# Fourth layer of a conv and attention stack on one core: the place of the rotary turning in VectorE's order

## What was changed

In a chunk with s % 4 == 1 VectorE turns q and k of the next image ahead of the maximum of that chunk. Before, it did so behind the maximum, the reciprocal of the chunk before and, where they stand there, the row logits. Nothing else is changed: the same instructions run with the same waits and signals.

```diff
                     k, s = cur
                     m, u, b = 8 * k + s, s % 2, 2 * k + s // 4
                     more = not isinstance(b, int) or b + 1 < B
+                    if more and s % 4 == 1:
+                        l3_rotary(b + 1)
                     dve.wait_ge(l3["sc"], L2_END["sc"] + m + 1)
                     dve.tensor_reduce(mx3[:, u, :], ps[:, 2 * u:2 * u + 2, :].rearrange("p a (h k) -> p (a h) k", k=HW), AX.X,
                                       ALU.max, negate=True).then_inc(l3["mx"], 1)
@@
                     dve.reciprocal(rc3[:, u, :], sm3[:, u, :]).then_inc(l3["rc"], 1)
                 if at[3] is not None:
                     row_logits(1, at)
-                if cur is not None and s % 4 == 1 and more:
-                    l3_rotary(b + 1)
                 if row_tile(at[9]) is not None:
                     row_stats(1, row_tile(at[9]), l3["t4"])
                 if at[3] is None:
```

## The program it belongs to

```python
b, n, H, DH = 16, 256, 8, 16
q = x @ Wq.T
k, v = split(x @ Wkv.T, 2)
q, k, v = to_heads(q), to_heads(k), to_heads(v)
q = q * cos + rotate_half(q) * sin          # the turning
k = k * cos + rotate_half(k) * sin
dots = einsum('bhid,bhjd->bhij', q, k) * DH ** -0.5
dots = einsum('bhij,gh->bgij', dots, Wpre)
attn = softmax(dots, axis=-1)
attn = einsum('bhij,gh->bgij', attn, Wpost)
out = einsum('bhij,bhjd->bhid', attn, v)
t = t + out.reshape(b, n, H * DH) @ Wo.T + bo
```

## Where the time went without the edit

| what | value |
|---|---|
| median of 3 runs | 1171.17 us (1167.64 to 1172.1) |
| profiled execution, its time | 1169.31 us |
| profiled execution, span | 1167.5 us |
| busy over the span: PE, DVE, ACT, POOL | 866.0, 728.8, 626.6, 550.1 us |
| fourth layer's maxima (L1512), first and last start | 738.1 and 1067.3 us |
| 903 to 944 us: PE, DVE, ACT, POOL busy | 36.64, 26.43, 21.07, 23.92 of 41 us |
| 903 to 944 us: granted TensorE clock | 1.00 |

### Profiler output for the unedited kernel

One profiled execution on the slowest core, in us unless ns is written; L12 is line 12 of the kernel. 1 busy time (PEld: TensorE's weight loads), 2 busy tenths in 40 slices (PEclk: granted clock), 3 DMA queues, 4 the chain that ended last, 5 costly groups with the idle time before them and its releaser, 6 DMA issues. The chain is left out here.

```text
span 1167.5 us, 22927 instructions
## 1 busy us (share of the span) xinstructions
PE 866.0 (74%) x7344; PEld 661.8 (57%) x7344; DVE 728.8 (62%) x1640; ACT 626.6 (54%) x1934; POOL 550.1 (47%) x594
## 2 busy tenths in 40 slices
PE   4778876994999999993007662899898999999417
PEld 2555555773666666662004541777777777777313
DVE  6999983775577777775930001576666666655675
ACT  4899984773787777782002121455555555545100
POOL 4888881565122222221026874566566565554101
PEclk9999997997799999996557776899999999999557
DMA  8600000000000000004012336000000000000202
GB/s 272 170 0 0 0 2 1 1 1 1 1 1 2 0 0 0 0 2 139 5 30 59 55 42 145 18 2 2 1 1 0 0 0 0 1 2 1 72 1 77
DMA packets 44275, 32.25 MB, mean 28 GB/s; under 512 B 2902, under 2 KB 41078, under 8 KB 44214
## 3 DMA queue, kind: packets, MB, share of 16 engines
q1 hardware_dynamic: 38311, 27.00, 7.9%
q0 software_dynamic: 5808, 4.46, 2.8%
q10 hardware_dynamic: 96, 0.03, 0.0%
HBM read 18.56 MB, written 12.86 MB: 27 GB/s over the span
## 5 line engine op out<-in xcount | busy, mean ns | idle before, releaser
L1011 ACT ACTIVATE arena<-ps,arena 128x256 f32<-128x256 f32 x256 | 117.7, 472 | 26.2 <-PE ps L2036 19.8
L2036 PEld LDWEIGHTS ps<-arena 128*128 128x128 f32 x1024 | 120.8, 192 | 15.1 <-issue 12.3
L2036 PE MATMUL ps<-arena 128*128 128x128 f32 x1024 | 128.6, 279 | 0.6 <-DVE wdn L1532 0.6
L2008 PE MATMUL ps<-arena,wdn 128*128 128x256 f32 x512 | 123.1, 384 | 2.3 <-POOL wdn L674 2.3
L928 ACT ACTIVATE arena<-ps,arena 128x256 f32<-128x256 f32 x256 | 118.0, 484 | 4.1 <-DVE arena L1297 3.5
L697 POOL TENSOR_TENSOR arena<-wpost,arena 128x512 f32<-128x512 f32 x64 | 66.5, 1040 | 107.0 <-DVE arena L1517 107.0
L1512 DVE TENSOR_REDUCE arena<-ps 128x4 f32<-128x1024 f32 x64 | 78.2, 1222 | 50.4 <-PE ps L2008 50.4
L2008 PEld LDWEIGHTS ps<-arena,wdn 128*128 128x128 f32 x512 | 94.6, 193 | 13.9 <-POOL wdn L674 2.8
L1297 DVE TENSOR_REDUCE arena<-ps 128x4 f32<-128x1024 f32 x64 | 78.1, 1221 | 16.8 <-PE ps L1865 16.5
L1002 ACT ACTIVATE wdn<-ps 128x512 f32<-128x512 f32 x64 | 38.2, 597 | 81.9 <-PE ps L2036 81.8
L590 POOL TENSOR_TENSOR big<-ra,const 128x128 f32 (+1 forms) x64 | 31.0, 484 | 104.3 <-DVE ra L1266 104.3
(11 more groups left out here) (307 smaller groups left out, 2189.6 us busy)
## 6 DMA issues: line engine op xcount, KB each, us to landing
rows_d<-big SPq DMA_DIRECT2D x2, 2048.0 KB, 8.7
big<-sums_d SPq DMA_DIRECT2D x4, 768.0 KB, 8.8
big<-in_x SPq DMA_DIRECT2D x4, 512.0 KB, 8.5
sums_d<-wdn SPq DMA_DIRECT2D x1, 2048.0 KB, 10.5
sums_d<-tt SPq DMA_DIRECT2D x1, 2048.0 KB, 15.6
out<-wdn SPq DMA_DIRECT2D x8, 256.0 KB, 2.1
arena<-in_wup SPq DMA_DIRECT2D x8, 170.5 KB, 2.4
wdn<-in_wdn SPq DMA_DIRECT2D x1, 1360.0 KB
```

What stands on the lines that cost most here:

```text
L1011: act.activation(p3[:, u, h, :], ps[:, 2 * u + h // 2, (h % 2) * HW:(h % 2 + 1) * HW], ACT.Exp, bias=mx3[:, u, h:h + 1], accum_out=sm3[:, ...
L2008: ins = pe.matmul(ps[:, 2 * u + t // 2, (t % 2) * HW:(t % 2 + 1) * HW], qx3[:, bu, 4 * c4 + t, :, :].rearrange("p h q -> p (h q)"), qk3[:, ...
L2036: pe.matmul(ps[:, 4 + kt, t * P:(t + 1) * P], p3[:, pc % 2, t, kt * P:kt * P + P], mix3[:, pc % 2, t, :], start=True, stop=True).then_inc( ...
```

## A guess before measuring

The prediction took TensorE to set the pace in the fourth layer's attention, busy 36.64 of 41 us, losing time only in waits. Its terms, -11.4 - 2 + 1 = -12.4 us, gave 1158.8 us, between 1154 and 1166.

## On the chip

Run time went down by 1.6%.

| | before | after |
|---|---|---|
| median | 1171.63 us (4 runs, 1167.64 to 1172.21) | 1151.09 us (4 runs, 1150.46 to 1153.09) |
| span of the profiled execution | 1167.5 us | 1149.0 us |

The changed kernel is faster: the ratio is 0.9835, 95% interval 0.9814 to 0.9857, which is 16.8 to 21.8 us of 1171.63. The forecast was 1158.8 us, 1154 to 1166.

The account below looks back on a forecast made before the run.

Parts of the forecast that it names:

- stall before the projection: Fourth layer's attention: output projection waits for the q and k shuffle's PSUM bank, 0.88 us in 13 waits; goes whole, -11.4 us.
- row transpose waiting for the normalised row: Fourth layer's attention: VectorE's chunk moves forward, so most of the row transpose's 2.4 us wait goes, -2 us.
- first two images: Fourth layer's attention: with no projection to wait, the late maximum may cost 1 us there.
- the way to the other side that was named: Chain maximum, exponential, reciprocal, mixing weights sets the pace: up to 0.9 us more in 15 images, 1184 us; slower 0.04.
- the late exponentials: ScalarE's exponentials start 0.1 to 0.8 us later; TensorE needs them two chunks on, about 7 us away, so unaffected.
- The rival that VectorE's shortened chunk is the cause as a whole: Experiments' rival: VectorE's chunk sets the pace; its idle time was filled and work behind the turning came earlier; no chance given.

## Looking back

### Why the prediction was wrong in size

Main cause of the measured outcome: TensorE sets the pace in this attention, and it stalled in the second chunk of 13 images before the output projection, because VectorE's shuffle of the next image's q and k still had to read the bank that the projection writes. With the turning at the head of the chunk the stall is gone. Chunks with a projection and a turning became 1.13 us shorter on average, 14.7 us in 13 images. With the stall alone put back, through another wait and with VectorE's new order kept, those chunks grew by 14.4 us and the kernel took 1160.41 us, against 1151.09 without it and 1170 to 1172 before.

Point by point, the terms in the fourth layer's attention as the prediction had them and as the traces have them, by distances between the score starts of the chunks:

| term | forecast | measured |
|---|---|---|
| stall before the projection, 13 images | -11.4 us | -14.7 us |
| row transpose waiting for the normalised row | -2 | -4.5 |
| first two images | +1 | -1.3 |
| waits in the first and third chunk of every second image, net | 0 | +3.1 |
| sum | -12.4 | -17.4 |

- That TensorE sets the pace, and that the stall goes whole: right. The maximum became 0.60 us later behind its scores (0.7 to 1.4 us was said) and the exponentials 0.15 us (0.1 to 0.8 us); that this chain sets the pace and makes the kernel slower, the way to the other side that was named, fell.
- The step that failed first is the size of the stall. The prediction took the wait row, 11.4 us or 0.88 us each. The row counts only the gap in front of the projection. Before: mixing starts 907.10, its modelled end is 909.05, the projection starts 909.90 after 0.85 us. After: mixing starts 899.55 and the projection at 901.34, 0.16 us ahead of the mixing's modelled end at 901.50. So from start to start it was 2.80 us and is 1.79 us, 1.01 us less, of which the wait row holds 0.85. And the projection's own row is 0.39 us instead of 0.49. Together 0.85 + 0.16 + 0.10 = 1.11 us, which is the 5.28 less 4.17 us from one chunk's scores to the next one's. The effect also shows in the 4.3 us of busy time that TensorE lost with no matmul removed.
- The Trainium skill, TensorE: Matmul & The Clock Gate, Single matmul latency, puts the part of a single bf16 matmul that does not depend on its columns at about 166 ns at the higher clock. Under Step-by-step: what each phase is for, it says that in a back-to-back stream the drain of one matmul overlaps the fill of the next. The 0.16 us of overlap here is of that size, but it is counted from a modelled end; what is measured is the 1.01 us between starts.
- The second term had the same fault and another. 2.4 us in 7 waits is what the PE row of the row transpose shows, but from chunk start to chunk start each such wait cost 0.64 us in the third chunk of every second image: 0.45 us before the transpose (2.18 us behind the scores, 1.73 after) and 0.19 us until the next matmuls (0.39 and 0.21). PEld, the weight load, had its own waits there, which the sum left out; waits view of the kernel before:

```profile
PEld ps L1804 <- DVE ra L1266: 3.8, 8, 0.7
```

With only the sine product moved behind the row work, and the projection's stall untouched, the kernel took 1163.39 us, 6.7 us below the kernel before run beside it. By the traces that is the 4.5 us of this term, the 1.3 us of the next, and 0.24 us in the third chunk of most of the other images, where the row was late too. The same chunk that cost 0.64 us more takes 6.69 us before and 6.05 both in that kernel and in the changed one.
- The third term had the wrong sign. In the second image TensorE's product with the values waited 1.3 us for VectorE's copy of bank 5, which stood behind the turning. With the turning ahead it does not wait, and what the late maximum may cost the first images is 0.1 us at most.
- The prediction said that nothing of the late exponentials reaches TensorE, which needs them two chunks on, and it had no term for what a TensorE that is no longer stalled meets next. Both missed. In the third chunk of every second image TensorE reaches the product with the values before ScalarE has copied bank 6, a copy that stands behind the exponentials in ScalarE's order, and sits idle there: 2.2 us in 5 waits, 0.46 us in the typical one. With only the cosine product and the shuffle at the head (the kernel took 1149.05 us) the exponentials are not late, and it still sits idle 0.31 us there. So about 0.15 us of it is the late maximum, and the rest is TensorE being early. With the stall put back the chunk is 0.53 us shorter than in the changed kernel and the wait is gone. Against the kernel before, the chunk is only 0.29 us longer, since that one lost 0.24 us there to the late row. In the first chunk of the same images the normalised row is late, since VectorE's instruction meets GpSimd's product:

Timeline of the kernel after:

```profile
892.49 1.05 POOL L674 TENSOR_TENSOR wdn<-arena,wpre 128x512 f32<-128x512 f32 x1
892.53 1.09 DVE L1266 TENSOR_SCALAR ra<-tt,rmv,rrs 128x128 f32 x1
```

The kernel before, the same place:

```profile
900.03 1.05 POOL L674 TENSOR_TENSOR wdn<-arena,wpre 128x512 f32<-128x512 f32 x1
...
900.46 0.71 DVE L1266 TENSOR_SCALAR ra<-tt,rmv,rrs 128x128 f32 x1
```

Its end, 893.62 and 901.17 us, follows the end of GpSimd's product (893.54 and 901.08) by 0.08 to 0.09 us in both, and the instruction takes 0.34 us at the median over the whole kernel. GpSimd's product starts 0.74 us behind the chunk's scores after the change (892.49 less 891.75) and 0.36 us before it (900.03 less 899.67), and the row transpose follows the row in both; this costs the chunk 0.37 us. With the stall put back, and with the sine product moved alone, this loss does not appear (5.65 and 5.69 us, 6.08 in the changed kernel, 5.71 before).

- All waits of these two chunks together are 4.3 us in the changed kernel: putting 14.4 us of stall back made the stretch only 10.1 us longer. The 3.1 us of the table are what is left of them against the kernel before.
- The rival that VectorE's shortened chunk is the cause as a whole fell. It keeps a part: the 6.7 us that came with the projection's stall untouched.
- Left open: about 1 us of the span's 18.5 lies outside the stretch, and the medians differ by 2 us more than the spans of the profiled executions. The runs of the kernel before spread over 4.6 us, so no cause is sought for it. What the sine product at 1.42 us costs by itself while the projection is free was not separated. In the changed kernel it met no GpSimd work. With only the cosine product and the shuffle at the head it started first and kept its time, and GpSimd's product paid; behind the row work it kept its time in 14 of 16 images.

### What to carry to other kernels

When an engine that sets the pace waits for a bank that another engine must first read out, move that read into the reader's own idle time, even ahead of work that looks more urgent, if that work's consumer is held by something else anyway. Size a stall by the distance from start to start of the instructions around it, not by the wait row: here the row said 0.88 us and the stall cost 1.13. Look for what the faster engine meets next: here 14.4 us of stall, put back alone, cost only 10.1 us, since 4.3 us of later waits went with it.

### What the runs showed of the hardware

- Behind a stall two matmuls have a longer row (0.49 against 0.39 us for the same two), and 0.16 us of overlap with the matmuls before them, counted from a modelled end, is lost: 0.26 us for each stall on top of its wait row, at a granted clock of 1.00.
- VectorE's fp32 product of two SBUF operands, 128x512, takes 0.69 us, and 1.42 us when it starts 0.19 us behind a GpSimd product of SBUF operands (909.88 behind 909.69). In the other order GpSimd pays: VectorE's product started 0.16 us ahead (897.97 and 898.13) and took 0.66 us, and GpSimd's took 1.40 us instead of 1.04. A 128x128 tensor_scalar of 0.34 us took up to 1.09 us behind a GpSimd product. The Trainium skill, SBUF — State Buffer, SBUF: two separate sides, calls the port pair that VectorE and GpSimd share an exclusive lock that the one which starts first holds for the whole instruction. The rows agree in that the second one pays; but VectorE's two ended 0.55 and 0.08 us behind the end of GpSimd's, less than the 0.69 and 0.34 us that they take alone, so not all of their work stood still.
